# The down product of a macaron block in f16 parts, the GELU product in PSUM, and the weight codes brought to PSUM by ScalarE

**Profiler page.** How to read it: one execution, slowest core, us unless ns; L and a number is a source line. 1 busy time by engine, 2 the same in 40 slices (tenths; PEclk the granted TensorE clock), 3 DMA queues, 4 the chain that set the end, 5 groups by cost and what they waited for, 6 DMA issues and landing times.

```text
span 722.4 us, 13063 instructions
## 1 busy us (share of the span) xinstructions
PE 679.8 (94%) x5037; PEld 476.2 (66%) x5037; DVE 477.0 (66%) x985; ACT 429.2 (59%) x634; POOL 195.3 (27%) x171
## 2 busy tenths in 40 slices
PE   5886899999989999999999999999999999999996
PEld 2454566767666777677677677686666676666664
DVE  6995964478767778667787676887757453354333
ACT  2542533343786877877877877877877863333332
POOL 3544500010343243323424324323341420000000
PEclk9998999999999999999999999999999999999999
DMA  2552000332403302203302304205200000000000
GB/s 94 181 180 68 30 8 1 44 44 37 53 2 46 45 2 46 46 2 45 46 1 46 45 2 64 27 1 78 43 2 1 2 31 1 1 0 30 1 1 30
DMA packets 25184, 25.80 MB, mean 36 GB/s; under 512 B 2595, under 2 KB 23331, under 8 KB 25123
## 3 DMA queue, kind: packets, MB, share of 16 engines
q1 hardware_dynamic: 24850, 24.83, 18.2%
q10 hardware_dynamic: 272, 0.13, 0.1%
HBM read 9.93 MB, written 2.10 MB: 17 GB/s over the span
## 4 chain that ended last, share of the span: by engine, by line
PE 57%; DVE 19%; ACT 12%; issue 9%; DMA 1%; POOL 1%; ACTq 0%; DVEq 0%
PE ps L856 31%; PE ps L907 5%; PE ps L909 5%; PE ps L910 5%; DVE T L669 4%; ACT Pf L491 4%; ACT L448 3%; DVE dT L651 2%; DVE ps L709 2%; PE ps L1005 2%; DVE il L674 2%; PE ps L1051 2%; ACT T L448 2%; PE ps L1028 1%; DVE wf L661 1%
## 5 line engine op out<-in xcount | busy, mean ns | idle before, releaser
L856 PE MATMUL ps<-yT,WU 128*128 128x512 f16 x768 | 188.0, 381 | 4.9 <-POOL WU L376 4.9
L856 PE MATMUL ps<-yT,WG 128*128 128x512 f16 x762 | 187.2, 382 | 0.5 <-DVE yT L598 0.3
L669 DVE SCALAR_TENSOR_TENSOR T<-ps,w_down,T 128x512 f32<-128x512 f32 x120 | 89.7, 748 | 103.9 <-PE ps L856 81.7
L398 POOL TENSOR_TENSOR Pl<-Pf,Ph 128x768 f16<-128x768 f32 x64 | 105.6, 1652 | 189.4 <-ACT Ph L498 189.1
L907 PE MATMUL ps<-WD,ih 128*128 128x256 f32 x480 | 149.9, 312 | 3.7 <-POOL WD L376 2.0
L452 ACT ACTIVATE ih<-T 128x512 fp32r<-128x512 f32 x120 | 75.7, 631 | 124.7 <-DVE T L669 124.7
L448 ACT ACTIVATE T<-ps,w_down 128x512 f32<-128x512 f32 x120 | 82.3, 685 | 89.2 <-PE ps L856 88.0
L909 PE MATMUL ps<-WD,ih 128*128 128x256 f32 x480 | 134.9, 281 | 0.0
L910 PE MATMUL ps<-WD,il 128*128 128x256 f32 x480 | 134.7, 281 | 0.0
L856 PEld LDWEIGHTS ps<-yT,WU 128*128 128x128 f16 x768 | 74.0, 98 | 88.7 <-POOL WU L376 6.1
L674 DVE TENSOR_TENSOR il<-T,ih 128x512 fp32r<-128x512 f32 x120 | 83.2, 693 | 50.2 <-ACT ih L452 49.7
(11 more groups left out here) (129 smaller groups left out, 898.3 us busy)
## 6 DMA issues: line engine op xcount, KB each, us to landing
QS<-HL SPq DMA_DIRECT2D x48, 128.0 KB, 4.4
KS<-HL SPq DMA_DIRECT2D x48, 128.0 KB, 4.3
out<-X SPq DMA_DIRECT2D x8, 256.0 KB, 2.6
X<-in_x SPq DMA_DIRECT2D x1, 1536.0 KB, 7.0
wqs<-in_wqkv SPq DMA_DIRECT2D x1, 768.0 KB, 4.4
X<-in_x SPq DMA_DIRECT2D x2, 256.0 KB, 3.2
pk<-in_gate_pk SPq DMA_DIRECT2D x4, 128.0 KB, 2.7
sc<-in_gate_sc SPq DMA_DIRECT2D x4, 128.0 KB, 2.8
```

What stands on the lines that cost most here:

```text
L398: pool.tensor_tensor(Pl[:, p % 2], Pf[:, p % 2], Ph[:, p % 2], ALU.subtract).then_inc(pl_done, 1)
L669: dve.scalar_tensor_tensor(out=t, in0=ps[:, up_bank(N), :], scalar=w_down[:, 1:2], in1=t, op0=ALU.mult, op1=ALU.mult).then_inc(inter_done, 1)
L856: mm = pe.matmul(out, w[:, a, kt, col], b(kt), start=(kt == 0 and j == 0), stop=(kt == KT - 1 and j == 2))
```

**Timings so far.**

| | before |
|---|---|
| profiled execution | 724.23 us, span 722.4 us |
| PE busy | 679.8 us (94%) |
| VectorE (DVE) busy | 477.0 us (66%) |
| ScalarE (ACT) busy | 429.2 us (59%) |
| GpSimd (POOL) busy | 195.3 us (27%) |
| gate and up matmuls, 128x512 f16 | 381 and 382 ns each, as modelled |
| down matmuls, 128x256 fp32r (shown as f32) | 281 to 312 ns each, as modelled |
| GELU, ACT 128x512 | 685 ns |
| times up, DVE 128x512, PSUM and SBUF to SBUF | 748 ns |
| high part, ACT 128x512 | 631 ns |
| low part, DVE 128x512 | 693 ns |
| chain that ended last | PE 57%, DVE 19%, ACT 12%, issue 9% |

**Task.**

```python
x = x + 0.5 * ffn(layernorm(x));  x = x + attn(layernorm(x));  x = x + 0.5 * ffn(layernorm(x))   # x: (8, 256, 256) f32

def dequant_nvfp4(W_packed, scales, block=32):      # two 4-bit codes per integer, low nibble first
    idx = jnp.stack([W_packed & 15, W_packed >> 4 & 15], axis=-1).reshape(N, -1)
    vals = NVFP4_LUT[idx]                            # 0, .5, 1, 1.5, 2, 3, 4, 6 and their negatives
    return (vals.reshape(N, K // block, block) * scales[:, :, None]).reshape(N, K)

def ffn(x):                                          # hidden 256, MLP 2048; xt: (2048 tokens, 256)
    gate = xt @ Wg.T ;  up = xt @ Wu.T               # weights from dequant_nvfp4
    gelu = jnp.tanh(0.7978845608028654 * (gate + 0.044715 * gate ** 3)) * gate * 0.5 + gate * 0.5
    inter = gelu * up
    return inter @ Wd.T

def attn(x):                                         # 16 heads of 16, alibi bias, causal
    q, k, v = split(x @ Wqkv.T + b_qkv)
    p = softmax(q @ k.T / 4 + slopes[h] * pos[k] + causal mask)
    return (p @ v) @ Wout.T + b_out
```

**Modification.** The down weights are kept as three f16 parts (high, low, and the high part divided by 1024) where they were two fp32r parts, and the two parts of the intermediate are f16; a third factor for down_W's scales joins those of the gate and up weights, and the residual update multiplies by it. ScalarE writes the third part with one more activation in each of the down rounds. VectorE writes GELU times up back into the up bank of PSUM, where ScalarE and VectorE read it for the two parts; the next up product therefore waits for the low part and not for the product. In the opening pass ScalarE copies the codes of each round to PSUM and VectorE scales them from there, in a step of its own (`expand`). The order of the queues moves too: on ScalarE the exponential of an even head pair comes ahead of the second `inter_high`, and the f16 copy of the odd pair's exponentials comes behind the next GELU; `cx` gets two buffers; the scales' loads go out first, and the first x loads are issued by ScalarE.

```diff
@@ -35,6 +35,7 @@
 WARM = 12
 Y_UP = 2.0 ** 11
 W_UP = 2.0 ** 12
+LOW = 2.0 ** 10
-        WD = sb("WD", [P, NT, 2, D], F32R)
+        WD = sb("WD", [P, NT, 3, D], F16)
-        ih = sb("ih", [P, 2, TILE], F32R)
-        ring = (cursor[0] + 31) // 32 * 32
-        T, cursor[0] = place("T", [P, 2, TILE], F32, ring)
-        il, _ = place("il", [P, 2, TILE], F32R, ring)
+        ih = sb("ih", [P, 2, TILE], F16)
+        T = sb("T", [P, 2, TILE], F32)
+        il = sb("il", [P, 2, TILE], F16)
+        Tx = sb("Tx", [P, 2, TILE], F32)
+        ihx = sb("ihx", [P, 2, TILE], F16)
+        ilx = sb("ilx", [P, 2, TILE], F16)
-        cx = sb("cx", [P, 2, D], F32)
+        cx = sb("cx", [P, 2, 2, D], F32)
...
                 if r == 0:
-                    for h in range(2):
-                        sp.dma_start(X[:, 2 * h:2 * h + 2, :], xv[:, 2 * h:2 * h + 2, :]).then_inc(x_first[h], 16)
+                    for w in range(3):
+                        sp.dma_start(sca[:, w, :], (gate_sc, up_sc, down_sc)[w][0::HD, :].rearrange("b (c j) -> b c j", j=P)).then_inc(sca_in, 16)
                 sp.dma_start(pk[:, r % 2, 0:columns(r)], codes(r)).then_inc(pk_in[r % 2], 16)
...
                     pool.tensor_tensor(weights(r, par, 1), split2(wf[:, r % 2, par, 0:columns(r)], ROUNDS[r][0]),
-                                       hi.bitcast(F32) if ROUNDS[r][0] == DOWNS else hi, ALU.subtract).then_inc(w_lo, 1)
+                                       hi, ALU.subtract).then_inc(w_lo, 1)
...
+            def w_values(r):
+
+                for par in range(2):
+                    act.wait_ge(dec2, 2 * r + par + 1)
+                    if r > 0:
+                        act.wait_ge(w_f, 2 * (r - 1) + par + 1)
+                    act.activation(ps[:, (VALUE, MISC)[par], 0:columns(r)], dU[:, par, 0:columns(r)].bitcast(F16)[:, 0::2],
+                                   ACT.Copy).then_inc(w_q, 1)
+
             def w_high(r):
                 for par in range(2):
                     act.wait_ge(w_f, 2 * r + par + 1)
                     act.activation(weights(r, par, 0), split2(wf[:, r % 2, par, 0:columns(r)], ROUNDS[r][0]),
                                    ACT.Copy).then_inc(w_hi, 1)
+                if ROUNDS[r][0] == DOWNS:
+                    act.wait_ge(w_hi, 2 * r + 2)
+                    n, m = ROUNDS[r][1:]
+                    act.activation(WD[:, n:n + m, 2, :], WD[:, n:n + m, 0, :], ACT.Copy, scale=1.0 / LOW).then_inc(w_small, m)
 
             def gelu(N):
                 act.wait_ge(g_ready, N + 1)
+                if N >= NT:
+                    act.wait_ge(inter_done, N - 1)
+                elif N >= 4:
+                    act.wait_ge(inter_done, N - 3)
+                act.activation(ring((T, Tx), N), ps[:, gate_bank(N), :], ACT.Gelu_apprx_tanh, scale=w_down[:, 0:1]).then_inc(gelu_done, 1)
+
+            def inter_high(N):
+                act.wait_ge(inter_done, N + 1)
                 if N >= NT:
                     act.wait_ge(d_done, N - 1)
                 elif N >= 4:
                     act.wait_ge(d_done, N - 3)
-                act.activation(ring((T, Tx), N), ps[:, gate_bank(N), :], ACT.Gelu_apprx_tanh, scale=w_down[:, 0:1]).then_inc(gelu_done, 1)
-
-            def inter_high(N):
-                act.wait_ge(inter_done, N + 1)
-                act.activation(ring((ih, ihx), N), ring((T, Tx), N), ACT.Copy).then_inc(hi_done, 1)
+                act.activation(ring((ih, ihx), N), ps[:, up_bank(N), :], ACT.Copy, scale=1.0 / LOW).then_inc(hi_done, 1)
 
             def qk_high(j, t):
                 q = 2 * j + t
@@ -503,15 +523,21 @@
                     act.wait_ge(o_ready, c)
                 act.activation(CT[:, 0], ps[:, MISC, :].rearrange("p (k t) -> p k t", k=KT), ACT.Copy).then_inc(ct_hi, 1)
 
-            for w in range(2):
-                act.dma_start(sca[:, w, :], (gate_sc, up_sc)[w][0::HD, :].rearrange("b (c j) -> b c j", j=P)).then_inc(sca_in, 16)
+            xv = x.rearrange("b (s p) d -> p (b s) d", p=P)
+            for h in range(2):
+                act.dma_start(X[:, 2 * h:2 * h + 2, :], xv[:, 2 * h:2 * h + 2, :]).then_inc(x_first[h], 16)
             act.wait_ge(const_init, 7)
             act.activation(warm[:], shift[0:1, 0:1], ACT.Gelu_apprx_tanh)
+            w_values(0)
             w_high(0)
+            w_values(1)
             y_high(0, 0, SCORE)
             y_high(0, 1, SCORE + 1)
             w_high(1)
+            w_values(2)
             w_high(2)
+            w_values(3)
+            act.wait_ge(sc_back, 4)
             for c in STEPS:
                 f, odd = tile_of(c), c % 2
                 for u in range(4):
@@ -519,11 +545,19 @@
                     N = NT * f + n0
                     last = odd and u == 3 and f + 1 < 2 * TILES
                     gelu(N)
+                    if u == 0 and batch(c - 1):
+                        p_high(c - 1, 7)
+                    if u > 0 and batch(c):
+                        p_high(c, 2 * u - 1)
                     if N == 0:
                         w_high(3)
                     for r in rounds_at(f, n0 - 1):
                         w_high(r)
+                    for r in rounds_at(f, n0)[:-1]:
+                        w_values(r)
                     inter_high(N)
+                    for r in rounds_at(f, n0)[-1:]:
+                        w_values(r)
                     if u == 3 and batch(c + 2):
                         qk_high(c + 2, 0)
                         qk_middle(c + 2, 0)
@@ -540,11 +574,16 @@
                         w_high(r)
                     if u == 1 and batch(c + 2):
                         y_high_att(c + 2)
+                    if batch(c):
+                        exps(c, 2 * u)
+                    for r in rounds_at(f, n0 + 1)[:-1]:
+                        w_values(r)
+                    inter_high(N + 1)
+                    for r in rounds_at(f, n0 + 1)[-1:]:
+                        w_values(r)
                     if last:
                         y_high(f + 1, 0, GATE)
-                    inter_high(N + 1)
                     if batch(c):
-                        exps(c, 2 * u)
                         p_high(c, 2 * u)
                     if u == 0 and batch(c + 1):
                         qk_high(c + 1, 1)
@@ -556,7 +595,6 @@
                         y_high(f + 1, 1, UP)
                     if batch(c):
                         exps(c, 2 * u + 1)
-                        p_high(c, 2 * u + 1)
                     if u == 0 and batch(c + 1):
                         qk_middle(c + 1, 1)
                     if f == 0 and odd and u == 2:
...
             def dequant(r):
                 u, cols, w = r % 2, slice(0, columns(r)), ROUNDS[r][0]
                 dve.wait_ge(pk_in[u], 16 * (r // 2 + 1))
+                if r > 0:
+                    dve.wait_ge(w_q, 2 * r)
                 for par in range(2):
                     dve.tensor_scalar(dT[:, par, cols], pk[:, u, cols], 28 - 4 * par, 19, ALU.logical_shift_left,
                                       ALU.arith_shift_right).then_inc(dec1, 1)
                 for par in range(2):
                     dve.wait_ge(dec1, 2 * r + par + 1)
                     dve.tensor_scalar(dU[:, par, cols], dT[:, par, cols], 0x8E00, None, ALU.bitwise_and).then_inc(dec2, 1)
+
+            def expand(r):
+                u, cols, w = r % 2, slice(0, columns(r)), ROUNDS[r][0]
                 dve.wait_ge(sc_in[u], 16 * (r // 2 + 1))
                 for par in range(2):
-                    dve.wait_ge(dec2, 2 * r + par + 1)
+                    dve.wait_ge(w_q, 2 * r + par + 1)
                     if r >= 2:
                         dve.wait_ge(w_lo, 2 * (r - 2) + par + 1)
-                    dve.scalar_tensor_tensor(out=wf[:, u, par, cols], in0=dU[:, par, cols].bitcast(F16)[:, 0::2],
-                                             scalar=w_up[:, w:w + 1] if w < DOWNS else 2.0 ** 14, in1=sc[:, u, cols], op0=ALU.mult,
+                    dve.scalar_tensor_tensor(out=wf[:, u, par, cols], in0=ps[:, (VALUE, MISC)[par], cols],
+                                             scalar=w_up[:, w:w + 1], in1=sc[:, u, cols], op0=ALU.mult,
                                              op1=ALU.mult).then_inc(w_f, 1)
 
             def inter(N):
                 dve.wait_ge(u_ready, N + 1)
                 dve.wait_ge(gelu_done, N + 1)
-                t = ring((T, Tx), N)
-                dve.scalar_tensor_tensor(out=t, in0=ps[:, up_bank(N), :], scalar=w_down[:, 1:2], in1=t, op0=ALU.mult,
+                up = ps[:, up_bank(N), :]
+                dve.scalar_tensor_tensor(out=up, in0=up, scalar=w_down[:, 1:2], in1=ring((T, Tx), N), op0=ALU.mult,
                                          op1=ALU.mult).then_inc(inter_done, 1)
 
             def inter_low(N):
                 dve.wait_ge(hi_done, N + 1)
-                dve.tensor_tensor(ring((il, ilx), N), ring((T, Tx), N), ring((ih, ihx), N).bitcast(F32),
```

(102 more changed lines are left out.)

**Effect.** New time over old: 0.9695, so faster.

The changed kernel takes 700.62 us, the median of 4 runs (699.65 to 702.23), against 723.89 us for the kernel before in 4 runs (718.85 to 724.61). The ratio is 0.9695 with a 95% interval of 0.9647 to 0.9743. The profiled execution took 699.65 us, with a span of 697.6 us.

The account below looks back on a forecast made before the run. It took TensorE to bound the pure and largely the attention passes, VectorE the opening. 724.5 - 6 (pure passes) - 6 (attention passes) - 5 (order) - 1 (opening) = 706.5 us, range 696 to 718 us.

Parts of the forecast that it names:

- the pure passes: Passes 1, 6 and 7, pure feed-forward, 48 slices: TensorE never waits, so the whole matmul saving lies on the path, 6 us.
- the f16 rate in the attention passes: Attention passes, 64 slices, TensorE busy 408.5 of 424.1 us: most of 8.3 us saved should arrive, counted as 6 us.
- the order: Exponential ahead of the high part takes 0.63 us of ScalarE off the way to transposed scores; with earlier GELU, 5 us.
- the product in PSUM: Up product now waits for the low part; counted only as possible cost, 0.4 us at each of 64 slices.
- The f16 rate: Twelve down matmuls per slice become f16 with 256 columns: 0.13 us less per slice, 17 us over all 128 slices.
- its slower way: Low-part waits at 64 slices, hand-overs costing 5 us in the opening, no order gain: 738 us; slower by over 0.2%: 0.05.
- The opening: Opening pass, set by VectorE, busy 77.9 of 96.0 us: work hardly shrinks, hand-overs added; 1 us gained, wide spread.

**Why the prediction was right on the total, and wrong in its terms.**

**The main cause.** The kernel gained 23 us by the medians and 24.6 us between the profiled executions, 21.2 us of it in the four passes with attention (407.4 us to 386.2 us). Three steps, taken one behind the other, make it up there; in another sequence their shares would differ. The new order of the ScalarE and VectorE queues with two cx buffers, put alone into the kernel before, gave 9.4 us (398.0 us; median 712.74 us). The f16 parts on top, with the product still in SBUF, gave 3.3 us (394.7 us; median 706.58 us). Keeping GELU times up in PSUM gave the last 8.5 us (386.2 us; median 700.62 us). The last step works by VectorE: the subtraction for the low part took 855 ns on average with both operands in SBUF and 685 ns with one in PSUM. With both in SBUF all 29 that began during one of GpSimd's subtractions for the attention ended only 0.54 to 0.55 us behind it; with one in PSUM 29 began so as well, and none took over 0.69 us. Over the 120 low parts of each kernel's page that is 102.6 - 82.2 = 20.4 us of VectorE's time, and TensorE's idle time ahead of the transposed scores, which need maxima that VectorE takes behind low parts, was 10.6 us with the product in SBUF and 0.7 us with it in PSUM. No run has the product in PSUM with the down product still in fp32r, so how much of the 8.5 us would come without the f16 parts is not shown.

**Direction and total: right, by terms that missed both ways.** 706.5 us was forecast in 696 to 718 us, and 700.62 us measured. The gain was forecast as 18 us and is 23 us. That the total lies within the range is in part luck: the pure passes gave 2.2 us for 6 forecast, the f16 rate in the attention passes 3.3 us for 6, the order 9.4 us for 5, and the product in PSUM, worth 8.5 us in the attention passes, had no term of gain.

**The f16 rate: right in size, wrong in where it arrives.** The prediction said that f16 down matmuls save 0.13 us per slice, and a slice went from 4.03 to 3.90 us. It counted 6 us for the pure passes (1, 6 and 7, all or nearly all feed-forward) and 6 us for the attention passes (2 to 5). It took 424.1 us for the latter, a stretch that begins 15.6 us ahead of them; no term of the sum hangs on that. With the f16 parts and the product in SBUF the three pure passes gained 5.3 us over the kernel with the order alone, but the attention passes only 3.3 us. With one fp32r down matmul of twelve left out of the kernel with the order alone, 0.12 us per slice, they moved by 3.1 us of 7.7 us. So there, less than half of TensorE's time saved reached the end while VectorE was held up by GpSimd: in both kernels the wait ahead of the transposed scores grew, from 8.2 us to 10.6 us and 10.4 us.

**The pure passes: the step that failed.** "All of it lies on the path: 6 us" was 2.2 us (0.84, 0.78 and 0.61 us). The f16 parts gave 5.3 us there and the new order 0.8 us, nearly all in pass 1; keeping the product in PSUM took 3.9 us back (202.7 us to 206.6 us). The price is the new wait of the up product for the low part. The timeline of the changed kernel shows it at the head of pass 7, where no down product stands between two up products:

```profile
633.62 0.60 PE L922 MATMUL ps<-yT,WU 128*128 128x512 f16 x2 [0.91 <-DVE il L729]
```

and ahead of the second transpose at the end of pass 6:

```profile
626.41 0.74 PE L916 MATMUL ps<-ident,yn 128*128 128x128 f32 x4 [0.43 <-DVE il L729]
```

Together 1.3 us per pass (0.91 + 0.43 us); with the product in SBUF, where the up product waits for the product alone, passes 6 and 7 are 1.2 and 1.3 us shorter. Inside a pure pass the wait is covered, since a down and a gate product, 2.6 us, lie between two up products.

**The order: right that it gains, wrong in which part and how much.** The prediction gave it 5 us, by taking 0.63 us of high part from the way to the transposed scores. ScalarE's order alone gave 3.9 us of the attention passes and left the idle time ahead of these scores at 12.0 us, from 13.6 us; VectorE's order and the second cx buffer, which were not run apart, gave 5.4 us more. Of the 9.4 us, 6.6 us are idle time of TensorE in the attention passes (14.9 to 8.3 us); the other 2.8 us lie in no wait of TensorE, and their cause stays open. The split between the two queues is rough: during pass 4 of the profiled execution with ScalarE's order alone TensorE was for a while granted 1.2 GHz (0.62 of full clock over 4 us), which by an estimate from the granted clock moves up to 1.7 us from the second share to the first. In the changed kernel the idle time ahead of the transposed scores is 0.7 us.

**PSUM for the product: missed.** The prediction knew it only as a cost, in its slower way (738 us by 0.4 us at each slice of the attention passes). With ScalarE's old order put back the up products did wait 7.6 us for low parts and the kernel took 708.69 us; with the new order GELU starts before the copy of the exponentials, and that wait is 3.1 us over the kernel. The prediction had no term for GpSimd standing in VectorE's way. The kernel before hid it: its low parts took 693 ns on average, and none of them ran beside one of GpSimd's attention subtractions for more than 0.02 us. The new ScalarE order alone put 29 of them there and made the average 858 ns. So PSUM for the product takes away a cost that the new order brings: ScalarE's new order was worth 3.9 us of the attention passes in the kernel before and 7.6 us in the changed one (there with VectorE's new order beside it).

The Trainium skill, in "SBUF — State Buffer", section "SBUF: two separate sides", says that a VectorE operation with two SBUF inputs and a GpSimd operation that reads SBUF lock each other out of a shared pair of ports for the whole instruction. By that rule the low part from PSUM runs free and the one from SBUF waits for GpSimd to end; the traces agree, with 0.69 us against 0.84 to 2.15 us under overlap.

**The opening: near, and not shown to be an effect.** 1 us was forecast with a wide spread, and 1.0 us measured (101.66 to 100.69 us). But another kernel with the changed opening took 101.99 us for it, and the clock granted to TensorE over the first 100 us was 0.97 in the kernel before and 0.93 in the changed one. So the hit is within what one profiled execution can tell. ScalarE's copies of the codes brought nothing: without them the opening took 99.54 us and the kernel 698.87 us.

**What to carry to other kernels.**

Before an operation of VectorE with two SBUF inputs moves in a queue, look at what GpSimd does at its new place: here one PSUM operand was worth 8.5 us in the passes where GpSimd subtracted at the same time, and cost 1.3 us per pass where it did not, by the bank that it holds longer. A matmul made faster pays in full only in stages where TensorE is the chain; in the mixed stages here it paid 3.3 of 8.3 us while VectorE was held up. Try a new order of the queues alone first: 9.4 us of this change needed no other number format.

**What the runs showed of the hardware that was not expected.**

- A VectorE subtraction of 128x512 with both inputs in SBUF, begun while GpSimd subtracts 128x768 in SBUF, ends 0.54 to 0.55 us after GpSimd in all 29 cases of one trace; it took up to 2.15 us instead of 0.69 us. A GpSimd subtraction that was first stays at 1.65 us; three that began 0.16 to 0.20 us behind the start of a VectorE one took 1.99 to 2.02 us.
- The 256-column f16 matmuls of the down product pass at 0.11 us each and the fp32r ones at 0.12 us, so the format alone is worth 8% of that product.
- VectorE's product with PSUM as input and output takes 754 ns and with SBUF as output 745 ns; ScalarE's high part takes 594 ns from PSUM and 627 ns from SBUF.
